# Edge one-hots compared from 16-bit tables with clipped keys, in a graph and mixture-of-experts kernel

## The diff under test

The tables `iota_key`, `iota_src` and `src_rem` become 16-bit floats, and the step between the quotients in a key falls from 2000 to 32. The combined key is no longer kept ready in a table. Per visit, the destination relative to the window is clipped from below at -1, and a second operation clips it from above at 20 and adds 32 times the quotient. `dst_hot` is now built ahead of `key_hot`, and the last `key_hot` compare signals `hot_ready`. The compares themselves are the same in number and size.

```diff
--- before.py
+++ after.py
@@ -25,7 +25,7 @@
 ROWS_IN = BATCHES + SLOTS
 NPAD = 1280
 SRC_PAD = 1250
-QSTEP = 2000
+QSTEP = 32
 STEPS = 64
 VISITS_MAX = (BATCHES * STEPS + 2) // SLOTS
 HOT = 32
@@ -175,10 +175,11 @@
         quot = view(W, 6848, P, NT)
         dst_f = view(U, UP, P, NT)
         src_f = view(U, UP + 352, P, NT)
-        key_all = view(U, UP + 704, P, TABLE, 2 * GROUP)
-        src_rem = view(U, UP + 1408, P, NT)
-        iota_key = view(U, UP + 1760, P, TILES * WIN)
-        iota_src = view(U, UP + 1960, P, TP)
+        rel_all = view(U, UP + 704, P, TABLE, GROUP)
+        quot_all = view(U, UP + 1056, P, TABLE, GROUP)
+        src_rem = U[:, UP + 1408:UP + 1408 + NT // 2].bitcast(F16)
+        iota_key = U[:, UP + 1760:UP + 1760 + TILES * WIN // 2].bitcast(F16)
+        iota_src = U[:, UP + 1960:UP + 1960 + 63].bitcast(F16)[:, 0:TP]
         iota_dst = view(U, UP + 2085, P, HOT)
         step_base = view(U, UP + 2117, P, STEPS)
         b_min = view(U, UP + 2181, P, TABLE)
@@ -893,7 +894,7 @@
             chain(nc.vector.tensor_scalar(quot, quot, TO_INT, TO_INT, ALU.add, ALU.subtract))
             did(nc.vector.scalar_tensor_tensor(out=src_rem, in0=quot, scalar=-float(TP), in1=src_f,
                                                op0=ALU.mult, op1=ALU.add))
-            did(nc.vector.tensor_scalar(key_all[:, :, 0:GROUP], by_batch(quot), float(QSTEP), None, ALU.mult))
+            did(nc.vector.tensor_scalar(quot_all, by_batch(quot), float(QSTEP), None, ALU.mult))
             low, high, span = stat[:, 1:2], small[0:TABLE, 73:74], small[0:TABLE, 14:15]
             ve.wait_ge(table_T, 1)
             chain(nc.vector.tensor_reduce(low, psum[0][0:TABLE, 0:P], AX, ALU.min))
@@ -904,9 +905,8 @@
             chain(nc.vector.tensor_scalar(above, step_base[0:TABLE, :], span, None, ALU.is_le))
             nc.vector.tensor_reduce(stat[:, 0:1], above, AX, ALU.add).then_inc(tables, 1)
             ve.wait_ge(table_T, 2)
-            chain(nc.vector.tensor_tensor(key_all[:, :, GROUP:2 * GROUP], by_batch(dst_f),
+            chain(nc.vector.tensor_tensor(rel_all, by_batch(dst_f),
                                           psum[2][:, 0:TABLE].unsqueeze(2).broadcast_to([P, TABLE, GROUP]), ALU.subtract))
-            did(nc.vector.tensor_tensor(key_all[:, :, 0:GROUP], key_all[:, :, 0:GROUP], key_all[:, :, GROUP:2 * GROUP], ALU.add))
             ve.wait_ge(table_T, 3)
             did(nc.vector.tensor_copy(rng[:, 0:TABLE], psum[3][0:2, 0:TABLE]))
             chain(nc.vector.tensor_reduce(visits_f, psum[3][0:1, 0:BATCHES], AX, ALU.add))
@@ -924,17 +924,21 @@
                 b = place.at()
                 step = ve.snap(place.step, min_val=0, max_val=STEPS - 1)
                 ve.wait_ge(counts_full[s], i + 1)
-                nc.vector.tensor_scalar(keys[s], key_all[:, bass.ds(b, 1), :].rearrange("p b j -> p (b j)"),
-                                        step_base[:, bass.ds(step, 1)], None, ALU.subtract).then_inc(keys_ready[s], 1)
+                nc.vector.tensor_scalar(keys[s][:, 0:GROUP], rel_all[:, bass.ds(b, 1), :].rearrange("p b j -> p (b j)"),
+                                        step_base[:, bass.ds(step, 1)], -1.0, ALU.subtract, ALU.max).then_inc(keys_ready[s], 1)
                 nc.vector.tensor_tensor(src_hot[s], iota_src.unsqueeze(1).broadcast_to([P, GROUP, TP]),
                                         src_rem[:, bass.ds(b * GROUP, GROUP)].unsqueeze(2).broadcast_to([P, GROUP, TP]),
                                         ALU.is_equal)
-                ve.wait_ge(keys_ready[s], i + 1)
+                ve.wait_ge(keys_ready[s], i * 2 + 1)
+                nc.vector.scalar_tensor_tensor(out=keys[s][:, GROUP:2 * GROUP], in0=keys[s][:, 0:GROUP], scalar=float(WIN),
+                                               in1=quot_all[:, bass.ds(b, 1), :].rearrange("p b j -> p (b j)"),
+                                               op0=ALU.min, op1=ALU.add).then_inc(keys_ready[s], 1)
+                nc.vector.tensor_tensor(dst_hot[s], iota_dst.unsqueeze(1).broadcast_to([P, GROUP, HOT]),
+                                        keys[s][:, 0:GROUP].unsqueeze(2).broadcast_to([P, GROUP, HOT]), ALU.is_equal)
+                ve.wait_ge(keys_ready[s], i * 2 + 2)
                 for j in range(GROUP):
-                    nc.vector.tensor_scalar(key_hot[s][:, j, :], iota_key, keys[s][:, j:j + 1], None, ALU.is_equal)
-                nc.vector.tensor_tensor(dst_hot[s], iota_dst.unsqueeze(1).broadcast_to([P, GROUP, HOT]),
-                                        keys[s][:, GROUP:2 * GROUP].unsqueeze(2).broadcast_to([P, GROUP, HOT]),
-                                        ALU.is_equal).then_inc(hot_ready[s], 1)
+                    ins = nc.vector.tensor_scalar(key_hot[s][:, j, :], iota_key, keys[s][:, GROUP + j:GROUP + j + 1], None, ALU.is_equal)
+                ins.then_inc(hot_ready[s], 1)
                 ve.reg_load(low_reg, rng[1:2, bass.ds(b, 1)])
                 ve.reg_mul(window[s], place.step, WIN)
                 ve.reg_add(window[s], window[s], low_reg)
```

## The program it belongs to

```python
# first graph layer: x is layer-normed nodes, edge_attr is [41250, 512]
msg = x[src] + edge_attr
msg = msg @ Wm.T + bm
agg = segment_sum(msg, dst, 1250)
agg = agg / maximum(degree, 1)
# second graph layer
agg = segment_sum(x[src], dst, 1250)
```

## The kernel as it stood

| what | value |
|---|---|
| median of 3 runs | 998.4 us (995.78 to 1001.49) |
| profiled execution, its own time | 994.13 us |
| profiled execution, span | 992.4 us |
| TensorE busy | 751.3 us, 76% |
| TensorE weight loads busy | 475.5 us, 48% |
| VectorE busy | 527.1 us, 53% |
| ScalarE busy | 177.3 us, 18% |
| GpSimd busy | 182.7 us, 18% |
| mean granted TensorE clock | 0.881 |

### One profiled run, no edit

The page is one execution under the profiler, slowest core; times in us unless marked ns, Lnnn a source line. Parts: engine busy times, 40 slices in busy tenths (PEclk is TensorE's granted clock), DMA queues, the critical chain, the costliest instruction groups (busy, mean ns, idle before and its releaser), DMA issues.

```text
span 992.4 us, 14727 instructions
## 1 busy us (share of the span) xinstructions
PE 751.3 (76%) x5047; PEld 475.5 (48%) x5047; DVE 527.1 (53%) x1448; ACT 177.3 (18%) x337; POOL 182.7 (18%) x207
## 2 busy tenths in 40 slices
PE   1566676677689949499578999039999999889873
PEld 1444454455447843245435555027855455555431
DVE  7696787877870252799532333328123202250986
ACT  3121120010041100011100000014133302243112
POOL 4000000000010000122460000565100000020696
PEclk9997888887999989799558999659999999979787
DMA  4899989999930003999375666543060000220002
GB/s 172 298 372 387 319 310 335 347 347 334 348 143 1 1 2 144 358 349 348 100 200 204 236 225 212 161 120 135 37 254 1 0 1 0 87 87 0 1 0 104
DMA packets 60141, 175.65 MB, mean 177 GB/s; under 512 B 9186, under 2 KB 36834, under 8 KB 48824
## 3 DMA queue, kind: packets, MB, share of 16 engines
q1 hardware_dynamic: 51128, 164.68, 45.8%
q0 software_dynamic: 8960, 10.29, 3.9%
HBM read 132.63 MB, written 42.28 MB: 176 GB/s over the span
## 4 chain that ended last, share of the span: by engine, by line
PE 51%; DMA 21%; DVE 13%; POOL 7%; issue 3%; SPq 3%; ACT 1%; POOLq 0%; DVEq 0%; ACTq 0%
PE psum L1277 20%; DMA X<-in_edge_attr 12%; PE psum L1367 7%; DMA spare<-in_edge_attr 6%; PE psum L1297 5%; PE psum L1496 4%; PE psum L1507 4%; DVE late L1225 4%; PE psum L1552 4%; POOL slots L655 2%; PE psum L1302 2%; DVE ln_st L865 2%; SPq L478 1%; POOL U L663 1%; PE psum L1486 1%
## 5 line engine op out<-in xcount | busy, mean ns | idle before, releaser
L1297 PE MATMUL psum<-X 128*32 128x128 f32 x1728 | 74.8, 327 | 61.5 <-DMA X<-in_edge_attr 52.5
L627 POOL TENSOR_TENSOR ln_rs<-ln_ve,small 125x1 f32<-125x1 f32 x60 | 43.3, 722 | 298.8 <-DVE ln_ve L869 297.0
L1297 PEld LDWEIGHTS psum<-X 128*32 128x32 f32 x1728 | 55.8, 130 | 74.6 <-DMA X<-in_edge_attr 41.4
L1367 PE MATMUL psum<-AT,hi 125*128 125x500 f32 (+1 forms) x240 | 55.0, 366 | 43.0 <-ACT hi L717 43.0
L934 DVE TENSOR_SCALAR spare<-U,X 128x200 bf16<-128x200 f32 x328 | 83.6, 319 | 0.0
L1277 PE MATMUL psum<-HT,W 128*128 128x417 f32 (+1 forms) x192 | 67.3, 512 | 0.0
L1367 PEld LDWEIGHTS psum<-AT,hi 125*128 125x128 f32 x240 | 41.0, 196 | 51.6 <-ACT hi L717 45.3
L709 ACT ACTIVATE X<-psum 128x128 f32<-128x128 f32 x81 | 22.5, 278 | 241.1 <-PE psum L1297 219.3
L1277 PE MATMUL psum<-HT,late 128*128 128x417 f32 (+1 forms) x144 | 57.3, 554 | 3.2 <-DVE late L1225 2.3
L929 DVE TENSOR_TENSOR spare<-U 128x500 bf16<-128x500 f32 x82 | 55.7, 679 | 0.3 <-issue 0.3
L1367 PE MATMUL psum<-AT,lo 125*128 125x500 f32 (+1 forms) x240 | 54.5, 364 | 0.2 <-DVE lo L997 0.2
(11 more groups left out here) (237 smaller groups left out, 1211.1 us busy)
## 6 DMA issues: line engine op xcount, KB each, us to landing
X<-in_edge_attr SPq DMA_DIRECT2D x54, 1024.0 KB, 7.3
spare<-in_edge_attr SPq DMA_DIRECT2D x27, 1024.0 KB, 7.1
slots<-zeros SPq DMA_DIRECT2D x1, 27648.0 KB, 89.1
spare<-slots SPq DMA_DIRECT2D x10, 768.0 KB, 6.6
slots<-U SPq DMA_DIRECT2D x8, 768.0 KB, 5.4
W<-in_moe_w SPq DMA_DIRECT2D x10, 512.0 KB, 4.8
W<-in_w SPq DMA_DIRECT2D x2, 2048.0 KB, 10.7
late<-in_tv_w SPq DMA_DIRECT2D x1, 4096.0 KB, 14.0
```

The costliest lines, as they stand in the source:

```text
L627: pl.tensor_tensor(o, v, minus_half[0:v.shape[0], :], ALU.pow).then_inc(inv_std_ready, 1)
L1297: mm = nc.tensor.matmul(psum[s][HOT * f:HOT * (f + 1), 0:P], dst_hot[s][:, j, :], edge_rows[s][:, j * D + f * P:j * D + (f + 1) * P], star ...
L1367: mm = nc.tensor.matmul(b[:, 0:w], part[0:TP, n % (2 * GROUP), f * P:(f + 1) * P], AT3[:, s, c:c + w], start=opens, stop=False, skip_group ...
```

## On the chip

Run time went up by 0.91%.

| | before | after |
|---|---|---|
| median of 7 runs each | 995.78 us (989.67 to 1001.49) | 1004.2 us (1001.73 to 1007.5) |
| ratio, with its 95% interval | | 1.0091 (1.0054 to 1.0128) |
| profiled execution, its own time | 994.13 us | 1003.73 us |
| span | 992.4 us | 1002.0 us |
| VectorE busy | 527.1 us | 518.3 us |

A ratio is taken from fast runs alone, those not more than 1.5% above the fastest of their kernel, while medians and spreads are of all runs, so a ratio isn't the quotient of two medians.

What follows compares the result with a forecast made beforehand. Edge-row loads were taken to bound the edge phase; 180 ns saved less 230 added makes VectorE 50 ns a visit busier, 4 us over 82 visits inside 48 us of slack, setup saving about 0.5 us: 997.5 us, range 989 to 1003.

Steps and rivals of the forecast that it cites:

- the edge phase is paced by the transfers and VectorE has slack: Edge phase, about 20 to 285 us: 81 edge-row loads of 1 MB set the pace; VectorE has 48 us of slack.
- the price of the added wait: VectorE, per visit: a second wait on its own semaphore, listed beside the added operation's 230 ns without a size of its own.
- the faster key compares: VectorE, per visit: 16-bit operands halve the streaming of four key compares, giving back about 180 ns.
- one more small operation: VectorE, per visit: the added operation for the clipped key sum costs about 230 ns.
- the bad case: VectorE in visits where it already lags: added operation and wait cost some 0.1 us in each of 81, about 1005 us.
- the strongest way to the other side: Added operation and wait put VectorE on the path where it lags: about 1005 us; slower by over 0.5% had chance 0.12.
- one add less: Setup: one 352-element add leaves, saving about 0.5 us.
- No gain for the source compare: VectorE, per visit: the 679 ns source compare keeps an operand repeated along the inner axis, so no gain expected.

## Afterwards

### Why the prediction was wrong

**The main cause.** The change put a wait for the new key sum behind the 673 ns source compare. VectorE's sequencer (its register work has rows of its own in the trace, apart from the datapath's operations) stands at that wait, and only then queues the four key compares and does its register work for the next window and batch: two loads of a register from SBUF, 309 and 317 ns, and 222 ns of arithmetic among it. From the end of the key sum to the flush add this takes about 1.5 us (206.38 to 207.84 in one visit), while the queued compares fill about 0.9 of them. VectorE then sits idle for some 0.6 us a visit (40.5 us in 69 visits between 40 and 288 us, 42.1 us in all), where the kernel before had 0.6 us in all. There the wait was met 0.65 us earlier in the visit, which left the sequencer some 0.2 us to spare. With the key sum moved ahead of the source compare, and nothing else, that idle time fell to 0.9 us and the kernel took 996.5 us, which can't be told from the time before (ratio 1.0018, 0.9987 to 1.0049), against 1004.2 us as changed. With only the register work for the window moved ahead of the wait, which leaves VectorE's operations and their order alone, the idle time was 16.4 us between 40 and 288 us and the kernel took 998.3 us (ratio 1.0036, 0.9997 to 1.0074).

**That the edge phase is paced by the transfers and VectorE has slack: right before, but no longer after.** Before, the chain of waits from 20 to 300 us was 62.9% edge-row transfers. After, it is the first line here; the second is that of the kernel with the key sum moved ahead of the source compare (by line, share of the stretch):

```profile
by line: DMA X<-in_edge_attr 23.6%; issue 16.9%; PE psum L1301 11.7%; DVE spare L940 9.5%; DVEq L366 4.6%; PE psum L1306 4.6%; DMA spare<-in_edge_attr 3.4%; PE psum L1281 3.3%; DVE X L927 2.7%; DVE X L933 2.3%; DVE U L956 1.9%; DVE X L936 1
...
by line: DMA spare<-in_edge_attr 40.7%; DMA X<-in_edge_attr 16.0%; PE psum L1301 15.8%; PE psum L1306 6.6%; PE psum L1281 6.5%; issue 6.2%; DVE spare L940 0.9%; PE psum L1310 0.8%; DVEq L942 0.8%; PE psum L1326 0.6%; ACT H L704 0.6%; DVE X 
```

After the change transfers are 27.0%, and most of what they lost has moved to VectorE, its sequencer (DVEq) and issue; with the key sum moved they are 56.7% again. The slack was real: it shows in the time that VectorE waited at the flush add for TensorE, 40.9 us before and 12.6 after, so by that account 28.3 of the 42.1 us were absorbed. The rest is set against shorter work on the datapath, and the last flush add came 5.2 us later. The way to the transfers leads over TensorE, which can't begin a visit without its one-hots, and a slot's next load is issued only after its visit. TensorE's waits for the last of the one-hots at the start of a visit, 40 to 288 us, before, after, and with the key sum moved:

```profile
PE psum L1297 <- DVE X L935: 0.8, 1, 0.8
...
PE psum L1301 <- DVE spare L940: 12.3, 11, 1.4
...
PE psum L1301 <- DVE spare L940: 0.9, 1, 0.9
```

TensorE's idle time at that line without a named cause also rose, from 2.3 to 19.9 us, and is 10.7 us with the key sum moved; what it waited for there isn't shown.

**The step that failed: the price of the added wait.** The prediction set the faster key compares (180 ns) against one more small operation (230 ns) and a second wait, and so had operation and wait together cost 50 ns a visit net, or 0.1 us in the bad case. The wait had no term of its own: busy time was counted as the only use of VectorE. The hole that the wait left measured 0.53 to 0.65 us in the four visits between 200 and 212 us. The case named as the strongest way to the other side, added work and wait in visits where VectorE already lags, for 1005 us at a chance of 0.12, was the one that came. That its time was about right is luck: it had a hole too small by a factor of five or six and let all of it reach the end, where most of it was absorbed.

**The compares: right, with sizes a little off.** The key compare was to lose 45 ns and lost 53 (319 to 266); four of them one after the other take 0.81 us instead of 1.02. The added operation was to take 230 ns and took 156. So by the datapath alone the visit got shorter (212 ns less for 156 more), not longer by 50 ns, and VectorE's busy time over the whole kernel fell from 527.1 to 518.3 us. The 0.5 us that one add less was to save in the setup doesn't show: the first flush add starts at 24.1 us, against 23.9 before. The gain was worth nothing where it stood: with the tables back at 32 bits, the compares took 1.02 us again and the kernel 1000.9 us (ratio to before 1.0072, 1.0033 to 1.0111). The Trainium skill, in "VectorE: DVE Perf Modes", section "The perf-mode tier table (the rule you actually need)", has a one-source operation at four times the basic rate for bf16 operands and at twice that rate for fp32 ones. For 200 elements at the clock of 0.96 GHz that the Trainium skill gives in section "Specifications" of "VectorE: DVE Perf Modes", this is an estimate of 52 ns less, and the measured 53 ns agrees, here for 16-bit float input and bf16 output.

**No gain for the source compare: right.** It went from 679 to 673 ns. The Trainium skill, in "VectorE: DVE Perf Modes", section "What auto-detection actually checks", asks 16-bit elements with a step of plus or minus one in every tensor for the doubled rate of a two-source operation; here the remainder is repeated along the inner axis, and the trace agrees.

**A late wait alone makes a hole.** In the kernel before, with 32-bit tables and no added operation, one wait altered so that it also asks for the end of the source compare gave 15.5 us of idle time between 40 and 288 us and 998.5 us (ratio 1.0041, 1.0005 to 1.0077). So a later wait costs by itself, but less than the whole effect: in the changed kernel the work queued behind the wait is shorter, 0.93 us to the end of the last compare against 1.25. That run can't tell the hole from the 0.1 us a visit by which the wait also holds back the key compares.

**What stays open.** In the two profiles the stages behind the edge phase take 707.4 us before and 711.8 after, with the same code. In the profiles of the four experiments they take 708.5 to 711.2 us, 711.2 with the key sum moved, whose median still fell to that of before, so the 4.4 us aren't shown to belong to the change. In that profile the edge phase even ended 3.7 us earlier than before the change (281.3 and 285.0 us), and the later stages took 3.8 us more; whether a shorter edge phase is worth anything to this kernel stays open. Each is one execution; the runs of the kernel before alone spread from 987.5 to 1004.4 us.

### What to carry to other kernels

An engine has two things to watch: what its datapath does, and how far its sequencer is ahead. In this kernel a wait of VectorE for itself cost almost nothing while what was queued covered the register work behind it; before adding such a wait, find the register loads between it and the next operation that others depend on, and set their sum against the operations still queued. To hide such a wait, put the short dependent operation first and the long independent one behind it, or do the bookkeeping ahead of the wait. A datapath that gets faster behind a wait that is met too late gives its gain back as idle time, as the narrow tables did here.

### What the runs showed of the hardware

- VectorE's sequencer takes 309 and 317 ns to load a register from SBUF, and 222 ns for the register arithmetic of one window. Each load takes longer than the 8-element operation on the datapath (230 ns), and none of this is in the busy time that the page of the profile gives.
- Before the change, in the visit shown, the sequencer's wait for the keys was met at 204.21 us, where the operation that makes them ended, and its first register load ran at 204.4 us, while the datapath was at the source compare and had all the key compares before it. The flush add, which it queued after all the register work, started at 205.85 without a gap. From the wait's release to the flush add it took 1.64 us, where the kernel after the change takes 1.46 with the datapath idle at the end, so the register work was covered with some 0.2 us to spare. The Trainium skill, in "Advanced Engine Details and Errata", section "Sequencer Loop", says that the sequencer pushes instructions for the engine into a queue; the trace agrees.
- Idle time put down to issue can be an engine's own late sequencer. It was 12.7 us in 23 visits of the unrolled rounds (40 to 145 us, constant waits) and 22.4 us in 37 visits of the loop (165 to 280 us), so 0.55 and 0.61 us a visit: it isn't the loop, nor its computed wait values.
- The price of waiting openly for an operation just before on VectorE: with the key sum directly behind the operation that it needs, 11.7 us of idle time in 82 visits, 0.14 us each.
